# Feed-forward products beside attention in three f16 parts, with new orders of work

### What does this kernel compute?

```python
def attn(x):
    q, k, v = (einsum('btc,hcd->bhtd', x, W) for W in (Wq, Wk, Wv))
    scores = einsum('bhtd,bhsd->bhts', q, k) / sqrt(64) + rel_table[clip(s - t + 16, 0, 32)]
    w = softmax(where(causal, scores, -inf))
    return concat_heads(einsum('bhts,bhsd->bhtd', w, v)) @ Wp + bp

def ffn(x):
    x_prev = x shifted one token later, zeros first
    xr = mu_r * x + (1 - mu_r) * x_prev
    xk = mu_k * x + (1 - mu_k) * x_prev
    return sigmoid(xr @ W_r.T) * (square(relu(xk @ W_k.T)) @ W_v.T)

x = x + layernorm(attn(layernorm(x)))
x = x + layernorm(ffn(layernorm(x)))
```

### What does the change do?

The weights W_r, W_k and W_v are scaled by powers of two found from their largest values and split into high and low f16 parts, at repetitions 2 to 5. In each repetition ScalarE copies the mixed tokens and the squared keys to f16, GpSimd subtracts the copy to leave the low part, and TensorE forms the gate, key and value products as three f16 products each. The f32 working buffers share one region with the f32 weights, which are loaded again for the last eight blocks; those blocks stay in f32. The scales enter the activations and the epsilon of the last normalisation. The order of the tasks in the two shared PSUM banks and the order of the work in the loop's body change on every engine; on VectorE the root steps, maxima, bias additions and low parts are ordered anew in the same way as shown for TensorE and GpSimd. The splits of the remaining attention weights move from the end of the first repetition to its start.

```diff
@@ -48,9 +49,9 @@
           "ffn": (FFN_LAG, N + 2)}
 
 
-TASKS = [("o2", 1, "prev"), ("o3", 0, "prev"), ("q0", 0, "qkv"), ("ffn", 1, "ffn"), ("o0", 1, "att"),
-         ("q1", 0, "qkv"), ("v0", 1, "qkv"), ("o1", 0, "att"), ("k0", 1, "qkv"), ("k1", 0, "qkv"), ("v1", 1, "qkv"),
-         ("x2t", 0, "mix"), ("proj", 1, "proj"), ("rk", 0, "mix")]
+TASKS = [("o2", 1, "prev"), ("o3", 0, "prev"), ("ffn", 1, "ffn"), ("q0", 0, "qkv"), ("o0", 1, "att"),
+         ("o1", 0, "att"), ("v0", 1, "qkv"), ("q1", 0, "qkv"), ("k0", 1, "qkv"), ("k1", 0, "qkv"),
+         ("v1", 1, "qkv"), ("x2t", 0, "mix"), ("proj", 1, "proj"), ("rk", 0, "mix")]
 BANK = {name: bank for name, bank, _ in TASKS}
 PART = {name: part for name, _, part in TASKS}
 NAMES = [name for name, _, _ in TASKS]
...
+        wr_last, wk_last = (free_x[:, (4 + k) * 2 * C:(5 + k) * 2 * C].rearrange("p (k n) -> p k n", n=C) for k in range(2))
...
@@ -515,8 +534,8 @@
             held(band_out[1], 16)
             for first in range(0, P, REPEAT):
                 sp.dma_start(bandT[first:first + REPEAT], shifted(1, first)[:, :, 0:WIN]).then_inc(bandT_in, 16)
-            for dst, src in ((wr_sb, w_r), (wk_sb, w_k), (wv_sb, w_v)):
-                sp.dma_start(dst[:], src.rearrange("(k p) n -> p k n", p=P)).then_inc(small_in, 16)
+            for i, src in enumerate((w_r, w_k, w_v)):
+                sp.dma_start(ffn_f32[:, i], src.rearrange("(k p) n -> p k n", p=P)).then_inc(small_in, 16)
             sp.dma_start(bp_sb[:], bp.rearrange("(o c) -> o c", o=1).to_broadcast([P, C])).then_inc(small_in, 16)
             for i, mu in enumerate((mu_r, mu_k)):
...
                         load_shift(m, par, 0, 1)
-                    if has["xt"] and (not isinstance(m, int) or n > -LEAD):
-                        load_head(n + HEAD_LEAD)
                     if has["next"] and par == 0:
                         load_values(m, par)
-                    if has["next"]:
-                        load_shift(m, par, 1, 0)
+                    if has["xt"] and n > -LEAD:
+                        load_head(n + HEAD_LEAD)
+                    if has["prev"]:
+                        store_chunk(m, par, 1, 1, at)
                     if has["proj"]:
                         load_outputs(n, par, at)
-                        load_residual(n - PROJ_LAG)
-                    if has["prev"]:
-                        store_chunk(m, par, 1, 1, at)
+                    if has["next"]:
+                        load_shift(m, par, 1, 0)
                     if has["next"] and par == 1:
                         load_values(m, par)
+                    if has["proj"]:
+                        load_residual(n - PROJ_LAG)
                     if has["att"]:
                         store_chunk(m, par, 0, 0, at)
...
@@ -748,21 +777,29 @@
                 last.then_inc(full["x2t"], 1)
 
             def tail_gate_and_key(n, span):
-                pe.wait_ge(mixed_ready, 2 * KT * (n - MIX_LAG + 1))
+                if n == MIX_LAG:
+                    pe.wait_ge(split_lo, FFN_SPLITS)
+                pe.wait_ge(mixed_lo, n - MIX_LAG + 1)
                 bank = opened("rk", n, span)
                 for k in range(KT):
-                    pe.matmul(bank[:, 0:C], mixed[:, 0, k, :], wr_sb[:, k, :], start=k == 0, stop=k == KT - 1)
+                    for step, (a, w) in enumerate(((0, 0), (0, 1), (1, 0))):
+                        pe.matmul(bank[:, 0:C], mixed_parts[:, a, 0, k, :], ffn_split[:, w, 0, k, :],
+                                  start=k == 0 and step == 0, stop=k == KT - 1 and step == 2)
                 for i in range(KT):
                     for k in range(KT):
-                        last = pe.matmul(bank[:, C + i * P:C + (i + 1) * P], wk_sb[:, k, i * P:(i + 1) * P],
-                                         mixed[:, 1, k, :], start=k == 0, stop=k == KT - 1)
+                        for step, (w, a) in enumerate(((0, 0), (0, 1), (1, 0))):
+                            last = pe.matmul(bank[:, C + i * P:C + (i + 1) * P], ffn_split[:, w, 1, k, i * P:(i + 1) * P],
+                                             mixed_parts[:, a, 1, k, :], start=k == 0 and step == 0,
+                                             stop=k == KT - 1 and step == 2)
                 last.then_inc(full["rk"], 1)
 
             def tail_value(n, span):
-                pe.wait_ge(k_act_ready, n - FFN_LAG + 1)
+                pe.wait_ge(key_lo, n - FFN_LAG + 1)
                 bank = opened("ffn", n, span)
                 for k in range(KT):
-                    last = pe.matmul(bank[:, 0:C], k_act[:, k, :], wv_sb[:, k, :], start=k == 0, stop=k == KT - 1)
+                    for step, (a, w) in enumerate(((0, 0), (0, 1), (1, 0))):
+                        last = pe.matmul(bank[:, 0:C], key_parts[:, a, k, :], ffn_split[:, w, 2, k, :],
+                                         start=k == 0 and step == 0, stop=k == KT - 1 and step == 2)
                 last.then_inc(full["ffn"], 1)
 
             pe.wait_ge(ident_ready, 1)
@@ -774,17 +811,16 @@
                     n = 2 * m + par
                     pair = (at + LEAD) % NPAIR
                     ring = (m + LEAD // 2) // (NPAIR // 2) % 2 * T
-                    if has["att"]:
-                        score(m, par, 0, 1, at)
-                    if has["next"]:
-                        ring = pe.snap(ring)
-                        if span.lo == -1:
-                            pe.wait_ge(ones_ready, 3)
-                            pe.wait_ge(band_scaled, 1)
-                        fill(m, par, 0, at)
                     if has["prev"]:
                         weigh_values(2, m, par, 1, span)
+                    if has["next"]:
+                        fill(m, par, 0, at)
+                    if has["att"]:
+                        score(m, par, 0, 1, at)
+                    if has["prev"]:
                         weigh_values(3, m, par, 1, span)
+                    if has["ffn"]:
+                        tail_value(n, span)
                     if has["att"]:
                         score(m, par, 0, 2, at)
                     if has["next"]:
@@ -793,8 +829,6 @@
                         score(m, par, 0, 3, at)
                     if has["qkv"]:
                         project_qk("q0", n, pair * P, ring, span)
-                    if has["ffn"]:
-                        tail_value(n, span)
                     if has["next"]:
                         fill(m, par, 2, at)
                     if has["att"]:
@@ -804,39 +838,37 @@
                         fill(m, par, 3, at)
                     if has["att"]:
                         weigh_values(0, m, par, 0, span)
+                        weigh_values(1, m, par, 0, span)
+                    if has["qkv"]:
+                        project_v("v0", n, 4 * par, pair // 2 * 2 * P, ring, span)
+                    if has["next"]:
+                        transpose_maxima(0, n)
                     if has["qkv"]:
                         project_qk("q1", n, pair * P, ring, span)
-                        project_v("v0", n, 4 * par, pair // 2 * 2 * P, ring, span)
-                    if has["next"]:
-                        transpose_maxima(0, n)
+                    if has["next"]:
+                        fill(m, par, 4, at)
                     if has["att"]:
                         score(m, par, 0, 6, at)
-                    if has["next"]:
-                        fill(m, par, 4, at)
-                    if has["att"]:
                         score(m, par, 0, 7, at)
-                        weigh_values(1, m, par, 0, span)
-                        score(m, par, 0, 8, at)
                     if has["next"]:
                         fill(m, par, 5, at)
                     if has["qkv"]:
                         project_qk("k0", n, pair * P, ring, span)
                         project_qk("k1", n, pair * P, ring, span)
+                    if has["att"]:
+                        score(m, par, 0, 8, at)
                     if has["next"]:
                         fill(m, par, 6, at)
                     if has["qkv"]:
                         project_v("v1", n, 4 * par + 2, pair // 2 * 2 * P, ring, span)
+                    if has["mix"]:
+                        tail_residual_transpose(n, span)
                     if has["att"]:
                         score(m, par, 0, 9, at)
                         score(m, par, 0, 10, at)
                     if has["next"]:
                         fill(m, par, 7, at)
-                    if has["mix"]:
-                        tail_residual_transpose(n, span)
                     if has["proj"]:
-                        if span.lo == PROJ_LAG:
-                            pe.wait_ge(vec_setup, TAIL_READY)
-                            pe.wait_ge(wp_ready, 2)
                         tail_project(n, par, span)
                     if has["att"]:
                         score(m, par, 0, 11, at)
...
@@ -1016,16 +1054,34 @@
                 nc.scalar.copy(x2T[:, :, 1:P + 1],
```

(174 more changed lines are left out.)

266 lines of the change are left out of this document (146 added, 120 removed).

### What does the profiler show before the change?

The page is one execution under the profiler, slowest core; times in us unless marked ns, Lnnn a source line. Parts: engine busy times, 40 slices in busy tenths (PEclk is TensorE's granted clock), DMA queues, the critical chain, the costliest instruction groups (busy, mean ns, idle before and its releaser), DMA issues. The chain is left out here.

```text
span 2224.4 us, 75124 instructions
## 1 busy us (share of the span) xinstructions
PE 2111.2 (95%) x29456; PEld 1432.2 (64%) x29456; DVE 1945.6 (87%) x5210; ACT 1685.6 (76%) x2529; POOL 1697.1 (76%) x1372
## 2 busy tenths in 40 slices
PE   3798889999999999999999999999999999999986
PEld 1355556666676666667766666776666676666665
DVE  6777778999999999999999999999999998888857
ACT  2478788777878877887787788778877878877734
POOL 4376777788888888888888888888888887777752
PEclk9899999999999999999999999999999999999988
DMA  7111112232322323232232333223232322212251
GB/s 176 30 50 45 41 44 67 53 76 70 74 61 63 71 57 74 71 74 61 64 71 55 75 71 74 61 65 70 56 74 70 75 59 57 59 50 67 66 110 42
DMA packets 336784, 147.13 MB, mean 66 GB/s; under 512 B 172976, under 2 KB 335664, under 8 KB 336432
## 3 DMA queue, kind: packets, MB, share of 16 engines
q1 hardware_dynamic: 336432, 142.33, 26.9%
HBM read 24.25 MB, written 43.06 MB: 30 GB/s over the span
## 5 line engine op out<-in xcount | busy, mean ns | idle before, releaser
L1736 POOL TENSOR_TENSOR probs<-probs_f,probs 128x1024 f16<-128x1024 f32 (+3 forms) x704 | 1121.0, 1602 | 340.4 <-ACT probs L1002 338.0
L984 ACT ACTIVATE probs_f<-score_ps,score_unit 128x1024 f32<-128x1024 f32 (+3 forms) x704 | 620.6, 882 | 240.0 <-DVE score_ps L1293 114.9
L1277 DVE TENSOR_REDUCE row_max<-max_ps 128x2 f32<-128x1024 f32 (+2 forms) x640 | 632.4, 1005 | 17.2 <-PE max_ps L692 14.3
L1002 ACT CAST probs<-probs_f 128x1024 f16<-128x1024 f32 (+3 forms) x704 | 566.9, 814 | 12.3
L726 PEld LDWEIGHTS misc<-v_pair,probs 128*128 128x128 f16 x4608 | 415.0, 97 | 40.0 <-issue 29.1
L726 PE MATMUL misc<-v_pair,probs 128*128 128x65 f16 x4608 | 438.5, 194 | 0.6 <-issue 0.6
L727 PE MATMUL misc<-v_pair,probs 128*128 128x64 f16 x4608 | 436.8, 193 | 0.0
L728 PE MATMUL misc<-v_pair,probs 128*128 128x65 f16 x4608 | 435.9, 193 | 0.0
L728 PEld LDWEIGHTS misc<-v_pair,probs 128*128 128x128 f16 x4608 | 418.0, 97 | 0.0
L727 PEld LDWEIGHTS misc<-v_pair,probs 128*128 128x128 f16 x4608 | 417.9, 98 | 0.0
L616 PE MATMUL misc<-xT,w_split 128*128 128x512 f16 x1536 | 370.5, 385 | 7.2 <-DVE w_split L1396 3.8
(11 more groups left out here) (182 smaller groups left out, 3650.1 us busy)
## 6 DMA issues: line engine op xcount, KB each, us to landing
v_pair<-v_calc SPq DMA_DIRECT2D x64, 516.0 KB, 3.6
o_scratch<-o_stage SPq DMA_DIRECT2D x128, 256.0 KB, 2.5
xh<-x SPq DMA_DIRECT2D x56, 128.0 KB, 2.1
x_res<-x SPq DMA_DIRECT2D x56, 128.0 KB, 3.2
out<-out_sb SPq DMA_DIRECT2D x56, 128.0 KB, 1.7
shift_all<-shift_row SPq DMA_DIRECT2D x256, 1.0 KB
probs<-wqkv SPq DMA_DIRECT2D x1, 3072.0 KB, 13.2
probs<-band_scratch SPq DMA_DIRECT2D x8, 144.0 KB, 6.5
```

Source lines behind the costliest of these rows:

```text
L984: nc.scalar.activation(dst, score_ps[t % 2][:, :, 0:width], ACT.Exp, scale=score_unit[:]).then_inc(exp_done, 1)
L1002: nc.scalar.copy(dst, src).then_inc(hi_done, 1)
L1277: last = dve.tensor_reduce(dst[:, :, i % 4:i % 4 + 1], max_ps[:, :, col:col + width], AX.X, ALU.max)
L1736: pool.tensor_tensor(low, copy_of(par + ahead, t)[:, 0:2 * width], high, ALU.subtract).then_inc(lo_done_pool, 1)
```

### What were the times without the change?

| what | value |
|---|---|
| time, median of three | 2222.81 us |
| span of the profiled execution | 2224.4 us |
| TensorE matmul busy | 2111.2 us, 95% |
| TensorE weight load busy | 1432.2 us, 64% |
| VectorE busy | 1945.6 us, 87% |
| GpSimd busy | 1697.1 us, 76% |
| ScalarE busy | 1685.6 us, 76% |
| DMA, q1, share of 16 engines | 26.9% |

### Faster or slower?

Change in run time: -0.6%.

The changed kernel takes 2207.78 us (median of four runs, 2206.33 to 2213.75) against 2222.46 us of the kernel before beside it: 0.994 of the time before, 95% interval 0.9926 to 0.9954. It is faster, by 14.7 us (0.7%) where the prediction had 35.

What follows compares the result with a forecast made beforehand. The prediction took TensorE to bound the loop. From 2223 us it took off 43 for cheaper products and added 8 for waits and start-up scaling: 2188 us, range 2168 to 2214.

Steps and rivals of the forecast that it cites:

- TensorE bounds the loop: Steady loop: TensorE busy for all 32.34 us of a repetition, VectorE 30.12, so a shorter TensorE program should shorten it.
- three f16 products for gate, key and value save 0.78 us a repetition: TensorE, gate, key and value products: 2.82 us removed, 2.04 added; about 43 us over some 55 repetitions.
- 2.04: TensorE time in us a repetition for the added f16 products: gate and value 1.36, key about 0.68.
- about 8 us of the gain are lost to waits and to the extra weight scaling at the start: Loop and start: waits from less slack and a longer chain to the gate product, plus weight scaling; about 8 us.
- the slack shrinks: VectorE under TensorE in each repetition: VectorE keeps 30.1 us, and the slack goes from 2.2 us to 1.4.
- The strongest way to the other side: Gate product: GpSimd's queue delays its operand, TensorE waits 1 us 55 times; with start-up cost 2235 us; slower given 0.10.

### Why was the prediction right in its direction and wrong in its size?

The main cause of the measured outcome: TensorE bounds the loop, and the three f16 products are cheaper for it than the f32 products. With all that they bring on the other engines that is worth 33.9 us (with the new orders and f32 products the kernel takes 2233.3 us, with f16 products and the reduction at the very start 2199.4 us). Two costs take more than half of that. The new orders cost 11.0 us by themselves (2222.3 us to 2233.3 us), and a reduction over partitions on GpSimd in the middle of the attention costs 8.4 us (2199.4 us to 2207.8 us). The sum is 11.0 - 33.9 + 8.4 = -14.5 us. It must come near the measured gain of 14.7 us, since the four kernels form one chain, and is no check; the traces are one. By them the new orders make the loop 7.7 us longer, the f16 products make it 34.4 us shorter (1797.3 to 1762.9 us), and the reduction delays the first gate product by 8.9 us (390.1 to 399.0 us).

The forecast time of 2188 us had a range of 2168 to 2214 us, in which 2207.8 us lies; but the range reached down to a gain of 9 us, and the gain is 0.42 of the 35 us forecast. That the time is in the range says little for the mechanism.

- That TensorE bounds the loop, so that a shorter TensorE program shortens the repetition, was right. With TensorE 0.72 us shorter and VectorE's busy time unchanged the least repetition fell from 32.34 to 31.73 us.
- That three f16 products for gate, key and value save 0.78 us a repetition, 43 us in all, was right in kind and 8% too large. They took 2.10 us and not 2.04, and saved 0.72 us, 39 us over 55 repetitions; 2.04 was an estimate from the output projection's products of the same width, 0.113 us each.
- That about 8 us of the gain are lost to waits and to the extra weight scaling at the start is the term that failed. It was one guess for two things that had to be priced apart, and it was short by more than half: going by the traces, 8.3 us were lost at the start and 11 us of the 39 in the loop, 19 us in place of 8. Of the 28 us between the 43 forecast and the 14.7 measured, 4 more are the size of the products, and 5 are the distance between the profiled executions and the medians.
- The start: the scaling was taken for a few small operations. The one that matters is GpSimd's reduction, 0.39 us in the records but 13.96 us of GpSimd's time. It stands where ScalarE and TensorE wait for GpSimd's probability tiles, so one repetition took 41.8 us for about 30. With the reduction moved behind the like one for the projection weights, ahead of the attention, the kernel took 2199.4 us. The row for it could have been seen beforehand: the kernel before has the same instruction at 65.58 us, with 5.91 us ahead of it for which the trace names no cause (the line stands below). The Trainium skill has such a gap in "GPSIMD Engine Reference", section "Instruction dispatch": the first call of freshly loaded code pays about 6 us, with no instruction in the profile. The trace agrees for the time ahead (6.21 us), but does not show what fills it; the 7.36 us behind is not in that section.
- The loop: VectorE was judged by its busy time, 30.1 of 31.6 us, and "the slack shrinks" was all that was said. What counted was the order of a few operations at the end of the repetition. The f16 parts make the way from the mix to the gate product longer by ScalarE's copy (0.61 us) and GpSimd's subtraction (1.16 us), so the mix was put ahead of a reduction to row maxima; that reduction, 1.2 us, then ends too late for TensorE's last tile, and TensorE loses 0.34 us in each repetition, about 19 us in all. With the new orders and f32 products the wait is there in all 43 repetitions of the stretch looked at; with the maxima ahead of the mix it is gone and the kernel takes 2253.1 us; with them one place earlier, 2230.3 us. In both, the wait moved to the next score tile and grew. With the maxima ahead of the mix it was not the gate product that waited, though: ScalarE's copy of the late mix held back the exponential behind it.
- Part of it came back through the order of the tasks on TensorE, which the prediction did not look at. The two transposes of the maxima fell from 0.41 to 0.23 us together, since 128-row matmuls follow them now and not 64-row ones. The two groups of q products grew by 0.19 us in the same way, since 64-row matmuls follow them now, and gains elsewhere come to some 0.24 us net. So -0.72 + 0.34 - 0.18 + 0.19 - 0.24 give the -0.61 us of the least repetition.
- The strongest way to the other side was that GpSimd's queue holds the operand of the gate product back by 1 us, 55 times, and the kernel ends at 2235 us. With the orders of before this is what happens, 0.91 us a repetition, and the kernel takes 2262.4 us; by the traces 11.1 us of the loss are in the loop and 23.2 at the start, so the 2235 was passed for more than the reason given (it is 2223 - 43 + 55 and holds none of the start-up cost that it names). The new orders take that wait away. Without GpSimd's two subtractions the changed kernel took 2208.0 us, the same as with them, and its loop was 1.6 us shorter, so their load costs next to nothing.

The reduction for the projection weights in the timeline of the kernel before:

```profile
65.58 0.37 POOL L1832 PARTITION_ALL_REDUCE wp_top_all<-wp_top  x1 [5.91 <-issue]
```

What stays open: the irregular waits above the least repetition. Their mean is 0.10 us before, 0.19 us after, and 0.04 us with the new orders and f32 products. Against the kernel before that is about 5 us of the result, and against the new orders with f32 products about 8 us, so they go with the f16 work. From 400 to 1800 us of the changed kernel they are above all waits for the small transfer of the row shifts (1.7 us in 5 waits) and of the value product for the low part of the keys (0.6 us in 3). With the subtractions left out the second are gone, but the first come to 4.6 us in 11 waits and the mean is 0.24 us; no run tells what sets them off.

### What carries over to other kernels?

A product that is shortened on the bounding engine pays only as far as the longer way to its operands fits into the other engines' orders: follow the way from its start, with durations, before trusting a slack taken from busy sums. Price a small set-up operation by the gap around a like one in the trace and not by its recorded duration, and put one on GpSimd where nothing waits for GpSimd. And split a change into "orders alone" and "work alone" to see what each is worth: here one was +11.0 us and the other -33.9 us. The first of these can hide in the second: the new orders pay only together with the work that needs them.

### What did the runs show of the hardware?

- A PARTITION_ALL_REDUCE that follows other GpSimd work has about 6 us ahead of it with no instruction (5.74 to 6.21 us, 13 times in the eight kernels) and, where GpSimd's tensor operations are ready to follow at once, 7.13 to 7.70 us behind it (in five kernels; 7.36 in the changed one). It is not paid once for a kernel: in the changed one the reduction at 71.74 us has 5.96 us ahead of it and that at 162.60 us has 6.21. A second one right behind the first cost 0.45 us.
- After TensorE had stood idle for 8.21 us, the same 512-column matmuls took 0.60 us for 0.38. The windows view of the changed kernel gives a granted clock of 1.00 ahead of the gap, 0.50 (1.2 GHz of 2.4) from 174 to 182 us and 1.00 from 183 us on:

```profile
150.00:162.00 12.00, 12.00 (x185) 7.79 (x183) 9.37 (x17) 9.31 (x15) 4.58 (x4) 1.00 0.43 82
...
174.00:182.00 8.00, 7.20 (x44) 3.58 (x40) 4.34 (x8) 6.62 (x9) 6.43 (x5) 0.50 0.12 35
183.00:190.00 7.00, 5.66 (x127) 4.09 (x124) 6.57 (x23) 6.32 (x11) 5.85 (x6) 1.00 0.01 4
```

- The same six q products of 512 columns take 1.30 us up to the next task where a 128-row product follows (the value product before the change) and 1.40 us where a 64-row one follows (after it); a transpose of the maxima takes 0.11 us and 0.20 us in the same way. So a step from matmuls over 128 rows to matmuls over 64 costs TensorE about 0.1 us here. The Trainium skill, "TensorEngine Tiling (Array Packing)", section "Key Properties", says that a change of tiling mode drains the engine. The traces show no drain, but they agree in that the step costs time, and the 0.1 us is theirs.
